# Expert stages with the tokens as weights and four experts as moving columns

### What is the reference?

```python
xn = (x - mean(x)) / sqrt(var(x) + 1e-5)          # over the 128 features
gate = xn @ gate_w.T + gate_b                       # 8 experts
counts[e] = how often e is among the best two of a token
expert_out = relu(einsum('sd,ehd->seh', xn, expert_w) + expert_b)
x = x + 0.5 * einsum('seh,e->sh', expert_out, counts) / (2 * 4096)
```

### Which lines change?

The expert matmuls now have 128 tokens as their weights and four experts' matrices side by side (512 columns) as the moving side; two matmuls, one into each half of the eight PSUM banks, make one tile of 128 tokens with all eight experts. A half of the banks holds four tiles of a chunk and is read by VectorE expert by expert, across four banks. Even experts are added straight into `x_sb`, odd experts into `acc`, and GpSimd adds `acc` to `x_sb` at the end of a chunk. There are no transposes back. The biases go into the matrices: the saved transposed tokens have 1 added to them, so that the 128 features of a token sum to 128, and two matmuls with `ones` at the start of the first stage build the correction that is added to `ew`. The statistics of the second normalization are taken chunk by chunk between the accumulations, and the first two chunks are normalized inside of the stage. The weight products and their copies now stand behind the experts on TensorE. All hardware loops are written out.

```diff
@@ PE, order of the work
             ffn_front(0)
-            pe.wait_ge(w_loaded, 16 * 19)
-            weight_product("v")
...
-            pe.wait_ge(w_ready, 1)
-            experts(0)
-            pe.wait_ge(w_ready, 2)
+            pe.wait_ge(spread_ready, E)
+            for s in range(2):
+                nc.tensor.matmul(bank[s][:], ones[:], ews[:, 4 * s:4 * s + 4, :].rearrange("p e c -> p (e c)"),
+                                 start=True, stop=True).then_inc(spread_sum, 1)
+            experts(0)
+            pe.wait_ge(exp_used[0][0], 4 * 2 * PAIRS)
+            pe.wait_ge(w_loaded, 16 * 19)
+            weight_product("v")
+            pe.wait_ge(rot_w, 4)
+            for n in "qk":
+                weight_product(n)
+            pe.wait_ge(exp_used[0][1], 4 * 2 * PAIRS)
@@ PE, experts
-                for it in range(PAIRS):
-                    for e in range(E):
...
-                            nc.tensor.matmul(exp_ps[i][:], ews[:, e, :],
-                                             xnt_all[:, it * 2 * CH + p * CH:it * 2 * CH + (p + 1) * CH],
-                                             start=True, stop=True).then_inc(exp_ready[f][i], 1)
-                turn_back(PAIRS - 1)
+                for c in range(2 * PAIRS):
+                    for s in range(2):
...
+                            pe.wait_ge(exp_used[f][s], 4 * c)
                         for t in range(TPC):
+                            token = (c * TPC + t) * P
+                            ins = nc.tensor.matmul(bank[4 * s + t][:], xnt_all[:, token:token + P],
+                                                   ews[:, 4 * s:4 * s + 4, :].rearrange("p e c -> p (e c)"),
+                                                   start=True, stop=True)
+                        ins.then_inc(exp_ready[f][s], 1)
@@ VectorE, experts
+                def expert(c, e):
+                    s, column = e // 4, e % 4 * C
+                    products = banks[:, 4 * s:4 * s + 4, column:column + C]
...
+                        nc.vector.tensor_scalar(second_sum, products, 0.0, None, ALU.max).then_inc(exp_used[f][s], 1)
+                    else:
+                        total = second_sum if e % 2 else tiles
+                        nc.vector.scalar_tensor_tensor(out=total, in0=products, scalar=0.0, in1=total, op0=ALU.max,
+                                                       op1=ALU.add).then_inc(exp_used[f][s], 1)
+                for c in range(2 * PAIRS):
+                    for e in range(E):
+                        expert(c, e)
+                        if f == 0 and c > 0 and e in (3, 5, 7):
+                            chunk_statistics(c - 1, (e - 3) // 2)
+                        if f == 0 and c in (4, 5) and e == 1:
+                            v.wait_ge(means_ready[1], c - 3)
+                            normalize(1, 0, c - 4)
@@ VectorE, biases (the correction is added to ew before the counts are used)
+            def spread_biases():
+                for e in range(E):
+                    nc.vector.scalar_tensor_tensor(out=ews[:, e, :], in0=ident[:], scalar=eb[:, e:e + 1],
+                                                   in1=ew[:, e, :], op0=ALU.mult,
+                                                   op1=ALU.subtract).then_inc(spread_ready, 1)
+            def add_spread_biases():
+                v.wait_ge(spread_sum, 2)
+                for s in range(2):
+                    some = slice(s * E // 2, (s + 1) * E // 2)
+                    link(nc.vector.scalar_tensor_tensor(
+                        out=ew[:, some, :], in0=bank[s][:].rearrange("p (e c) -> p e c", c=C), scalar=1.0 / C,
+                        in1=ew[:, some, :], op0=ALU.mult, op1=ALU.add))
@@ GpSimd
+            def add_second_sums(f, c):
+                for s in range(2):
+                    pool.wait_ge(exp_used[f][s], 4 * (c + 1))
+                tiles = x_sb[:, c * TPC:(c + 1) * TPC, :]
+                nc.gpsimd.tensor_tensor(tiles, tiles, acc[c % 2][:].rearrange("p (t c) -> p t c", c=C),
+                                        ALU.add).then_inc(x_done[f], 1)
@@ ScalarE
+                    nc.scalar.activation(xnt_all[:, it * 2 * CH + p * CH:it * 2 * CH + (p + 1) * CH], work[p][:],
+                                         ACT.Identity, bias=ones[:, 0:1]).then_inc(xnt_saved[f][p], 1)
@@ every engine, an example
-            with v.Fori(0, PAIRS - 2) as it:
+            for it in range(0, PAIRS - 2):
                 two_chunks(it)
```

More of the change, by code:

```diff
@@ L188, in sem2 @@
             return [sem(f"{name}{p}") for p in range(2)]
-        bank = [ctx.enter_context(nc.psum_tensor(f"bank{i}", [P, CH], F32)) for i in range(8)]
+        banks = ctx.enter_context(nc.psum_tensor("banks", [P, 8, CH], F32))
+        bank = [banks[:, i, :] for i in range(8)]
         y_ps = bank[0:2]
@@ L196, in build @@
         gate_ps = bank[4]
-        exp_ps = [bank[0], bank[1], bank[2], bank[3]]
         v_ps = bank[0:2]
-        w_prod_ps = {"q": bank[7][:, 0:CH // 2], "k": bank[7][:, CH // 2:CH], "v": work[0][:, 0:C]}
+        w_prod_ps = {"q": bank[0][:, 0:CH // 2], "k": bank[0][:, CH // 2:CH], "v": bank[1][:, 0:C]}
         x_sb = sb("x_sb", [P, N_TILE, C])
@@ L215, in build @@
         weight = sb("weight", [P, E])
-        neg_b = sb("neg_b", [P, E])
-        b_sum = sb("b_sum", [P, 1])
         up = {n: sb(f"up_{n}", [P, 2, 2, DH]) for n in "qkv"}
@@ L229, in build @@
         acc = [sb(f"acc{p}", [P, CH]) for p in range(2)]
-        acc_of = [acc, [sb(f"acc_odd{p}", [P, CH]) for p in range(2)]]
         gates = sb("gates", [P, N_TILE, E])
@@ L292, in build @@
         ews_ready = {f: sem(f"ews_ready_{f}") for f in (0, 2)}
[L293 to L296, removed]
+        exp_ready = {f: sem2(f"exp_ready_{f}_") for f in (0, 2)}
+        exp_used = {f: sem2(f"exp_used_{f}_") for f in (0, 2)}
+        x_done = {f: sem(f"x_done_{f}") for f in (0, 2)}
+        spread_ready = sem("spread_ready")
+        spread_sum = sem("spread_sum")
         out_written = sem("out_written")
@@ L338, in build @@
             start_at_one += pair
-        for by_front in (tp_ready, xnt_ready, xnt_saved, gates_ready, exp_used, back_ready, x_done):
+        for by_front in (tp_ready, xnt_ready, xnt_saved, gates_ready):
             for several in by_front.values():
@@ L486, in _ @@
             load_outputs(B - 1)
[L488 to L492, removed]
+            for c in range(2 * PAIRS):
+                sp.wait_ge(x_done[2], c + 1)
+                sp.dma_start(out[c * CH:(c + 1) * CH, :].rearrange("(t p) c -> p t c", p=P),
+                             x_sb[:, c * TPC:(c + 1) * TPC, :]).then_inc(out_written, 16)
             sp.wait_ge(out_written, 16 * 2 * PAIRS)
@@ L534, in _ @@
             pool.wait_ge(consts, 10)
-            with pool.Fori(0, PAIRS) as it:
+            for it in range(0, PAIRS):
                 inverse_deviations(0, it)
[L539 to L546, removed]
@@ L547, in _ @@
-            pool.wait_ge(stack_init, 9)
-            for r in range(N_RING):
-                nc.gpsimd.memset(v_st[r][:, :, :, DH:DH + 1], 1.0).then_inc(stack_init, 1)
+            def add_second_sums(f, c):
[4 more added lines that the diff above has]
+                                        ALU.add).then_inc(x_done[f], 1)
@@ new lines, in inverse_deviations_of_chunk @@
+            def inverse_deviations_of_chunk(c):
+                tiles = slice(c * TPC, (c + 1) * TPC)
+                pool.wait_ge(var_ready[1], c + 1)
+                nc.gpsimd.tensor_tensor(rstd[:, tiles], var_eps[:, tiles], neg_half[:, 0:TPC],
+                                        ALU.pow).then_inc(rstd_ready[1], 1)
+            for c in range(2 * PAIRS):
+                add_second_sums(0, c)
+                if c < N_RING:
+                    nc.gpsimd.memset(v_st[c][:], 0.0).then_inc(stack_init, 1)
+                elif c < 2 * N_RING:
+                    pool.wait_ge(x_done[0], c + 1)
+                    for half in range(2):
+                        ones_from = half * HALF_ROWS + 32
+                        nc.gpsimd.memset(stack_k[c - N_RING][ones_from:ones_from + 32, :, :], 1.0).then_inc(stack_init, 1)
+                    pool.wait_ge(stack_init, N_RING + 2 * (c - N_RING) + 2)
+                elif c == 2 * N_RING:
+                    for r in range(N_RING):
+                        nc.gpsimd.memset(v_st[r][:, :, :, DH:DH + 1], 1.0).then_inc(stack_init, 1)
+                if c > 0:
+                    inverse_deviations_of_chunk(c - 1)
@@ L550, in _ @@
+            inverse_deviations_of_chunk(2 * PAIRS - 1)
             pool.wait_ge(stack_init, 12)
-            with pool.Fori(0, PAIRS) as it:
-                inverse_deviations(1, it)
             def split(n, p):
@@ L615, in _ @@
                 group(n, n % N_RING)
-            with pool.Fori(0, PAIRS) as it:
+            for it in range(0, PAIRS):
                 inverse_deviations(2, it)
+            for c in range(2 * PAIRS):
+                add_second_sums(2, c)
```

(102 more changed lines are left out.)

### What did one profiled run look like?

The page is one execution under the profiler, slowest core; times in us unless marked ns, Lnnn a source line. Parts: engine busy times, 40 slices in busy tenths (PEclk is TensorE's granted clock), DMA queues, the critical chain, the costliest instruction groups (busy, mean ns, idle before and its releaser), DMA issues.

```text
span 686.1 us, 14767 instructions
## 1 busy us (share of the span) xinstructions
PE 625.1 (91%) x5428; PEld 313.2 (46%) x5428; DVE 586.5 (85%) x1197; ACT 379.1 (55%) x758; POOL 165.5 (24%) x282
## 2 busy tenths in 40 slices
PE   2999885996999999999999999999999988668997
PEld 1974332553334444444444444444444333654443
DVE  6468889898997999999999999999999646457887
ACT  1610000454136988898898889888988965220000
POOL 4161001365202222312222222222222223000000
PEclk9999999899558999999999999999999999557999
DMA  9000000144300111111111111111110131200112
GB/s 293 25 1 0 0 1 0 46 136 163 116 34 16 56 31 32 58 52 31 36 58 50 29 40 57 47 33 41 57 44 17 39 107 63 70 1 0 31 32 61
DMA packets 34084, 34.40 MB, mean 50 GB/s; under 512 B 9952, under 2 KB 24544, under 8 KB 34016
## 3 DMA queue, kind: packets, MB, share of 16 engines
q1 hardware_dynamic: 34016, 33.50, 16.1%
HBM read 22.11 MB, written 10.75 MB: 48 GB/s over the span
## 4 chain that ended last, share of the span: by engine, by line
PE 77%; DVE 12%; issue 4%; DMA 3%; ACT 1%; POOL 1%; SPq 1%; DVEq 0%; POOLq 0%; ACTq 0%
PE bank L1151 23%; PE bank L1133 17%; PE bank L1036 15%; PE bank L1119 9%; DVE pmax L906 4%; PE bank L993 3%; PE bank L1115 2%; PE bank L985 2%; PE bank L1046 1%; DVE stats L737 1%; DVE prob L863 1%; PE bank L1162 1%; PE bank L1023 1%; DMA parts_dram<-parts 1%; PE bank L1102 1%
## 5 line engine op out<-in xcount | busy, mean ns | idle before, releaser
L906 DVE TENSOR_REDUCE pmax<-bank 128x1 f32<-128x512 f32 (+2 forms) x576 | 350.2, 682 | 12.0 <-PE bank L1119 11.9
L704 ACT ACTIVATE prob<-bank 128x512 f32<-128x512 f32 x576 | 312.3, 606 | 58.1 <-PE bank L1133 51.4
L1119 PE MATMUL bank<-stack_k,stack_q 48*128 48x128 bf16 (+2 forms) x1280 | 197.5, 275 | 1.9 <-DVE pmax L906 1.8
L1133 PE MATMUL bank<-stack_q,stack_k 50*128 50x512 bf16 (+3 forms) x768 | 191.3, 333 | 0.1
L1151 PE MATMUL bank<-prob,v_st 128*32 128x256 f32 (+2 forms) x2304 | 185.8, 395 | 0.5 <-POOL prob L599 0.5
L599 POOL TENSOR_SCALAR_AFFINE_SELECT prob<-prob 128x512 f32<-128x512 f32 x128 | 79.7, 641 | 213.1 <-ACT prob L704 213.1
L1036 PE MATMUL bank<-xnt_all,ews 128*128 128x512 f32 x256 | 118.6, 622 | 8.0 <-DVE acc_odd L827 4.5
L1133 PEld LDWEIGHTS bank<-stack_q,stack_k 50*128 50x128 bf16 x768 | 56.8, 94 | 130.6 <-ACT prob L704 109.7
L1119 PEld LDWEIGHTS bank<-stack_k,stack_q 48*128 48x128 bf16 x1280 | 88.2, 97 | 24.3 <-DVE pmax L906 15.2
L1036 PEld LDWEIGHTS bank<-xnt_all,ews 128*128 128x128 f32 x256 | 50.2, 200 | 70.7 <-issue 57.5
L1151 PEld LDWEIGHTS bank<-prob,v_st 128*32 128x32 f32 x2304 | 45.8, 108 | 53.5 <-issue 39.7
(11 more groups left out here) (94 smaller groups left out, 416.8 us busy)
## 6 DMA issues: line engine op xcount, KB each, us to landing
parts_dram<-parts SPq DMA_DIRECT2D x16, 384.0 KB, 3.5
stack_q<-parts_dram SPq DMA_DIRECT2D x32, 96.0 KB
stack_k<-parts_dram SPq DMA_DIRECT2D x32, 96.0 KB
x_sb<-x SPq DMA_DIRECT2D x4, 512.0 KB, 6.1
stack_q<-parts_dram SPq DMA_DIRECT2D x32, 64.0 KB
stack_k<-parts_dram SPq DMA_DIRECT2D x32, 64.0 KB
y_dram<-y_sb SPq DMA_DIRECT2D x64, 32.0 KB
y_sb<-y_dram SPq DMA_DIRECT2D x8, 256.0 KB, 2.8
```

The costliest lines, as they stand in the source:

```text
L704: nc.scalar.activation(prob[:, s % N_PBUF, :], st_ps[index % N_RING][:], ACT.Exp, scale=SCALE).then_inc(exp_done, 1)
L906: ins = nc.vector.tensor_reduce(pmax[:, j, qt:pieces[-1][0] + 1:step, c:c + 1], work[w][:].rearrange("p (a t) -> p a t", t=tiles * P), AX. ...
L1119: ins = nc.tensor.matmul(work[w][:, col:col + tiles * P], stack_q[r][rows, j // 2, qt * P:(qt + 1) * P], stack_k[r][rows, j // 2, k0 * P:( ...
L1133: ins = nc.tensor.matmul(st_ps[index % N_RING][:, col:col + w], stack_k[r][rows, j // 2, kt * P:(kt + 1) * P], stack_q[r][rows, j // 2, q: ...
```

### What were the times without the change?

| | |
|---|---|
| time, median of 3 runs | 686.98 us (686.29 to 689.74) |
| the profiled execution | 687.78 us, span 686.1 us |
| PE busy, VectorE busy, POOL busy, shares of the span | 91%, 85%, 24% |
| first matmul of the first expert stage | 45.05 us |
| granted TensorE clock from 34 to 45 us, from 116 to 121, from 612 to 620 | 1.00, 0.61, 0.50 |
| matmuls of the experts (L1036), all 256 records | 118.6 us busy |
| accumulation of one expert's result (L827), x112 | 0.75 us each |

### What was expected?

Both expert stages were taken as bound by TensorE. First products 7 us earlier, about 5 us in the last stage and 2 us from loops gave 686.98 - 14 = 673 us, shaded to 674, range 666 to 682.

### Faster or slower?

The kernel now needs 1.0% less time.

The changed kernel takes 681.64 us (median of 8 runs, 677.66 to 684.65) against 688.01 us of the kernel before on the same chip (8 runs, 686.29 to 689.74). The ratio is 0.9898, with a 95% interval from 0.9879 to 0.9916: faster by 1.0%, 7.0 us by the ratio and 6.4 us by the medians. The profiled execution took 680.20 us, span 678.5 us.

A forecast was written before the change was run, and what follows sets the result against it.

The forecast's parts named there:

- 7 up to the attention's first products: First expert stage and weight products: the attention's first products come near 116 us, 7 us earlier.
- The expert matmuls stay as long, only what stands around them can go: Both expert stages: the same 512 columns stream 64 times, so 54.9 us a stage remain.
- The start: 1.5 us earlier, behind an idle TensorE: First expert stage: weight products leave its front; choosing experts (7.9 us) plus biases (1.9 us) set a start 1.5 us earlier.
- The lower clock behind the idle TensorE: Start of the first expert stage: after an idle TensorE, a lower clock should cost about 2.5 us.
- 59 us from the first to the last matmul of the first stage: First expert stage: VectorE needs 6.8 us a chunk, level with TensorE's 6.86; 59 us to the last matmul.
- The weight products exposed behind the experts for 10.3 us: Behind the first expert stage: weight products (10.28 us), now exposed, and about 3 us of copies precede the first products.
- Written-out loops give 2 us: Hardware loops of the kernel: writing them out may give 2 us.
- The last stage gives 5 us: Last expert stage: three turn-backs inside go (2.6 us) and work behind the last matmul shrinks, together about 5 us.
- the 7 us of accumulations, turn-back and adding behind the last matmul: End of the last stage: about 7 us become four accumulations of about 0.7 us and one GpSimd add of 1.6 us.
- The way to the other side, GpSimd holding up VectorE in every chunk: Both expert stages: GpSimd's adds and powers, 1.6 us each, hold up VectorE; with slowed TensorE near 691 us; slower, chance 0.06.

### Why the kernel became faster by 1%, and by less than the sum of the prediction

The main cause of the outcome: in the kernel before, TensorE stopped three times in the first expert stage, for 2.1 to 2.4 us each, 6.6 us in all, until VectorE had added back a pair of chunks and taken its statistics in one block of 4.0 us; after the first stop its granted clock stood at 0.79 from 75 to 83 us, and 12 records took 7.11 us in place of 5.17. In the last stage of the same kernel, where VectorE adds back and takes no statistics, TensorE ran from 619.9 to 680.6 us without a stop. The change removes the stops. With the statistics taken in small steps as the only change to the kernel before, the time fell from 688.03 to 682.84 us, and the stage's last matmul ended at 106.5 us in place of 113.8: 5.2 us of the whole change's 6.4 by the medians, 4.5 of 7.0 by the ratios. With the block put back into the changed kernel it took 682.87 us, 1.2 us more than the changed kernel and with overlapping intervals: a block by itself then stopped TensorE for 0.47 us. The three turn-backs that stood between the matmuls of each expert stage (0.87 us each) are another 2.6 us a stage; that is read from the trace, and no run takes them out alone. A new collision in the same stage costs 4.9 us of waits.

The prediction put the time at 674 us with a range from 666 to 682, and its terms summed to 14 us of gain: 7 up to the attention's first products, 5 in the last stage, 2 from written-out loops. The direction held, and the time lies 0.4 us inside the range's upper edge; half of the sum was missing. In the profiled executions the gain was 7.6 us: 9.2 up to the first products and 1.6 in the last stage, and the rotation stage and the attention, which had no term, took back 3.2. That the first part came out above its forecast is luck: a start 1.0 us better and weight products 5.0 us cheaper than forecast covered 3.5 us that were missing inside of the stage. Point by point:

- **The expert matmuls stay as long, only what stands around them can go.** Right. The 64 matmuls of a stage took 57.6 us in the last stage, slow clock at the start included, and 32 records took 14.00 us where nothing held them. (Four times the 13.74 us of the trace are 55.0 us, where the prediction has 54.9.)
- **The start: 1.5 us earlier, behind an idle TensorE.** Right in kind; it was 2.5 us. The lower clock behind the idle TensorE was put at 2.5 us. It cost 1.8: the first 72 records took 32.70 us, where 30.9 would be the later rate. The kernel before had paid 2.1 us of the same kind (40 records in 19.30 in place of 17.2).
- **59 us from the first to the last matmul of the first stage.** It was 62.5. The step that failed: the term counts VectorE's accumulations and statistics and the lower clock, and nothing in it stands for the two normalizations that were moved into the stage. They took 3.42 and 3.75 us, because GpSimd's memsets of `stack_k`, which the change spreads over the same chunks, ran beside them, and TensorE waited 2.48 and 2.80 us behind them. With the memsets moved ahead of the stage the normalizations took 1.10 and 1.11 us, the two waits 0.17 us each and the stage 59.0 us (42.53 to 101.57), as forecast, in an execution whose slow start cost 3.2 us. Whether the whole kernel gains by that move isn't shown: it took 678.24 us (4 runs, ratio 0.9842 to 0.9913), in an interval that overlaps the changed kernel's.
- **The weight products exposed behind the experts for 10.3 us.** Mis-sized: 5.3 us there, 48 records in 5.29 us, where the kernel before took 10.28. Before, they ran with weight loads of 333 ns, behind the experts with loads of 192 ns; the price was taken from a stretch at the lower clock, which the view of the kernel before doesn't show (below). The first products came at 113.5 us, 2.5 us earlier than forecast. A gain from moving them isn't shown: with them back in front of the experts the first products started 1.0 us later and the kernel took 683.16 us, in an interval (0.9890 to 0.9944) that holds the changed kernel's ratio.
- **Written-out loops give 2 us.** Wrong. With the loops of the kernel before written out and nothing else it took 687.47 us, a ratio of 0.9990 (0.9976 to 1.0005).
- **The last stage gives 5 us.** Wrong: 1.6 us. The step that failed was the 7 us of accumulations, turn-back and adding behind the last matmul. They fit the stretch from 675.5 us, where the chain of waits goes over to VectorE, to 682.8, where the adding ends; TensorE's own timeline shows matmuls up to 680.6 us. So 2.2 us of that work stood behind the last matmul. Before:

```profile
678.71 1.88 PE L1036 MATMUL bank<-xnt_all,ews 128*128 128x512 f32 x4
...
680.77 1.32 PE L1023 MATMUL bank<-ident,acc_odd 128*128 128x128 f32 x8 [0.18 <-DVE acc_odd L827]
...
681.46 1.35 DVE L808 TENSOR_TENSOR x_sb<-x_sb,bank 128x512 f32<-128x512 f32 x2
```

  After, where the last matmul ends at 671.8 us:

```profile
671.87 0.69 DVE L871 SCALAR_TENSOR_TENSOR x_sb<-banks,x_sb 128x512 f32<-128x512 f32 x1 [0.95 <-PE banks L1074]
672.48 0.68 DVE L871 SCALAR_TENSOR_TENSOR acc<-banks,acc 128x512 f32<-128x512 f32 x1
673.07 0.68 DVE L871 SCALAR_TENSOR_TENSOR x_sb<-banks,x_sb 128x512 f32<-128x512 f32 x1
673.67 0.68 DVE L871 SCALAR_TENSOR_TENSOR acc<-banks,acc 128x512 f32<-128x512 f32 x1
674.49 1.26 POOL L540 TENSOR_TENSOR x_sb<-x_sb,acc 128x512 f32<-128x512 f32 x1 [5.60 <-DVE acc L871]
```

  The work behind the last matmul takes 3.9 us after (671.8 to 675.8; 4.4 were forecast). From the last matmul to the end of the span it is 5.5 us before (680.6 to 686.1) and 6.7 us after (671.8 to 678.5): the tail became longer, because half a chunk of accumulations and GpSimd's add stand in it. What the stage gained is about the turn-backs, less that.
- **The way to the other side, GpSimd holding up VectorE in every chunk.** This didn't come. Beside GpSimd's adds (1.27 us) accumulations kept their 0.68 us. Only the two normalizations beside the memsets were held up.
- **What no term had.** The rotation stage and the attention took back 3.2 us in the profiled execution. 1.5 us of it lie at the attention's first products: their eight records took 5.62 us, the first 4.5 us at a granted clock of 0.57, in place of 4.16. The other 1.7 lie in the attention, where the granted clock returned later. These are the windows in which it returned, before and after (columns: us, length, busy time and records of PE and PEld, busy time of the other engines, granted clock, DMA share, GB/s):

```profile
206.00:220.00 14.00, 14.00 (x149) 5.96 (x149) 10.39 (x17) 9.72 (x19) 2.79 (x5) 0.76 0.05 18
```

```profile
198.50:212.00 13.50, 13.50 (x119) 5.21 (x115) 8.53 (x14) 7.80 (x15) 2.40 (x5) 0.59 0.06 18
```

  In the 34 us ahead of either window the clock stood at 0.50, the lower of its two levels (1.2 of 2.4 GHz). The later return goes with neither layout. Over the first 60 us from the first maxima the clock was 0.62 in the changed kernel, in the one with the weight products put back in front, and in the kernel before with small steps alone, and from the first maxima to the last stage's choosing of experts these took 441.4 to 443.0 us. It was 0.66 in the kernel before, in that with its loops written out, and in the changed kernel with the memsets moved or with the block put back, and these took 439.3 to 440.6 us. That is one execution of each kernel, so why a kernel shows one or the other isn't shown. The changed kernel's eight runs spread over 7.0 us, the lowest (677.66 and 678.01) at a mean granted clock of 0.930, the others at 0.916 to 0.926; what the spread comes from stays open too.

### What carries over to other kernels?

Where VectorE empties the banks that a busy TensorE fills, its other work belongs in small pieces between the accumulations: here a block of 4.0 us stopped TensorE for over 2 us, small steps for 0.30. Before a new layout is written for it, try to spread the work in the old one, which gave 5.2 of 6.4 us here (by the medians). Work that is moved into a stage must be held against what every other engine does at that moment: a normalization of 1.1 us took 3.4 beside two memsets of GpSimd that had been put there by the same change. The end of an engine's work is read from its own timeline: the chain of waits leaves an engine when another one ends later, not when the first is done.

### What did the runs show of the hardware?

VectorE's normalization (a `tensor_scalar` from fp32 in SBUF to fp32 in SBUF) was held up beside GpSimd's memset: four of them took 3.42 us while two memsets took 3.69, and the memsets took what they take elsewhere (six in 11.05 us, 1.84 each). The first of the four ended 0.1 us behind the end of the first memset, the last 0.15 us behind the end of the second. Beside GpSimd's power operation it kept its 1.10 us, and VectorE's accumulations from PSUM kept their 0.68 us beside the same memsets (49 to 54 us of the run with the memsets moved). The Trainium skill, on its page "SBUF — State Buffer" in the section "Who interferes with whom", says that VectorE and GpSimd share a pair of ports, that a `tensor_scalar` in a two-port mode needs them for the whole instruction and the later of the two blocks fully, and that an instruction of VectorE outside of those modes with at most one SBUF input doesn't contend. The held normalizations and the untouched accumulations agree with it; which mode the normalization ran in no run shows. The normalization at 1.10 us beside the power operation, which had started 0.5 us earlier, doesn't show the block; GpSimd's spans in the profile are rough, and no run here settles it.

The granted clock in the profile reads 1.00 up to the first expert matmuls, yet fp32 weight loads of 128x128 took 333 ns there and 192 ns later, at a granted clock that also reads 1.00:

```profile
L1046 PEld LDWEIGHTS bank<-up_q,prob x16: 333/333/333, 36.9 to 40.1; 128*128 128x128 f32 x16
```

```profile
L1084 PEld LDWEIGHTS banks<-up_q,prob x16: 192/192/192, 106.6 to 108.3; 128*128 128x128 f32 x16
```

These are the weight products before and after (shortest, median and longest ns). In the kernel before, the loads of the first expert matmuls fell from 0.34 to 0.19 us at 49 us, with no change in the granted clock shown. The run with the weight products back in front of the experts tells which rate is which: there the view has the fall, and such loads took 192 ns while it read 1.00 (36.7 to 38.6 us) and 333 ns while it read 0.50 (40.6 to 44.2 us). So a price from the stretch between 33 and 49 us of the trace of before is one at the lower level, though the view doesn't say so. The Trainium skill, on "TensorE: Matmul & The Clock Gate" in the section "What's actually happening", calls the throttled state the default that activity releases. The loads at the lower level early in the execution fit the first half of that; TensorE was busy for 10.73 of the 11.45 us ahead of the first expert matmuls with its loads still at 333 ns, so what released it here isn't shown.
